# Four transformer blocks on one core: scores of two pairs of heads issued together, and the experts' first matrix one chunk further ahead of the second

## The chip, the core and the metric

The kernel runs on one core of a Trainium2 chip. It has five engines that run their own instruction queues and meet at semaphores: TensorE (PE in the profile; its weight loads are PEld), VectorE (DVE), ScalarE (ACT), GpSimd (POOL) and SyncE (SP), which issues the DMAs here. The metric is the device time of one execution in microseconds. Less is better.

## What is computed

The input x is 8 sequences of 256 tokens with 288 features, and a condition vector for each sequence. Four blocks follow one another. Blocks 0 and 1 are transformer blocks, block 2 rotates each token in a subspace of 64 dimensions by a matrix that depends on the condition, block 3 is a transformer block whose MLP is a mixture of four experts, of which each token uses two. The kernel computes all four experts for all tokens and weights them with cw, which is 0 for those not chosen.

```python
def block(x, c):                       # layers 0 and 1; layer 3 has experts in place of the MLP
    m0, m1, m2, m3, m4, m5 = split(silu(c) @ W_ada + b_ada, 6)
    h = layernorm(x) * (1 + m1) + m0
    q, k, v = split(h @ W_qkv + b_qkv) # 16 heads of 18 features
    a = softmax(q @ k.T * 18 ** -0.5)
    x = x + m2 * (a @ v @ W_proj + b_proj)
    h = layernorm(x) * (1 + m4) + m3
    return x + m5 * (gelu(h @ W_fc1 + b_fc1) @ W_fc2 + b_fc2)   # 288 -> 1152 -> 288

# block 2: x + (x U R - x U) U^T, U from a QR of P, R = expm(skew matrix of the condition)
# layer 3: hmid = gelu(x @ w1[e] + b1[e]); eo = hmid @ w2[e] + b2[e]; x + m5 * sum_e cw[e] * eo[e]
```

## The kernel before

**Units and rounds.** A unit is one sequence in one transformer layer, 24 in all (u = 0 to 23). A round r (from -1 to 24) does the attention of unit t = r, the MLP of unit m = r - 1, and the start of the attention of unit n = r + 1, woven into each other. The weave is written out by hand, once for each engine: each engine's block has its own loop over r with the same steps in its own order, and semaphores tie them. In layer 2 (rounds 17 to 24, which is block 3) the MLP of a round is expert 0, and a small matmul (gate) finds the experts' logits. In rounds 0 to 10 the steps of a QR decomposition lie between (beside), from round 3 on those of the matrix exponential too, in rounds 11 and 12 what follows from the QR, and in rounds 14 to 21 the rotation of block 2.

**Precision.** Most matmuls are made of three or so passes over a high and a low part of each operand: split_mm has 7 matmuls for one 128-column piece of fc1 (three for each of two row blocks and one for the rest and the bias).

**PSUM.** All 8 banks form one ring: fill takes the next bank and makes TensorE wait until what was in that bank 8 takes ago has been drained by ScalarE or VectorE. So the order in which TensorE's block calls fill sets which bank each result gets.

**The first part of a round.** by_feature(t, k) computes queries and keys by feature; ScalarE (qk_high) and VectorE (low) split them into a high and a low part. put(t, k) moves them by placing matmuls into a bank, from which ScalarE copies them into stack_q (k = 0 to 3) and stack_k (k = 4 to 7); put(t, 6) and what follows needs VectorE's low(t, 2). scores(t, p) computes the scores of heads 2p and 2p + 1 in four matmuls of 54 rows: the two heads lie in the two halves of the array's rows and go to two banks. For even p it waits until the stacks of p and p + 1 are there (put p/2 and 4 + p/2). VectorE takes the row maxima of each head out of its bank (maxima, L1753). max_rows(t) transposes all maxima (bank mT, L691, at L430) once all 16 are there; they go over a DMA into the stacks as a row, and only then scores_T, the transposed scores for the softmax, can start. Between these lie ln_transposes(m, 1), which VectorE's norm_x feeds, VectorE's split_h(m, 1), which fc1 of the MLP needs, and fc1 itself in five chunks (layer_fc1(m, 0) to (m, 4); chunk 4 is half as long). Each chunk is drained by two gelus on ScalarE (L1390) into g_hi and gf, and VectorE's split (L1802) makes g_lo of them.

**The experts' stage.** After the rounds come 25 units (MIX): expert 0 of the last sequence, whose first matrix round 24 has done, then experts 1, 2 and 3 for 8 sequences each. For each unit TensorE goes through five chunks; for each chunk it adds two 128-token halves of the second matrix (fc2_part: 12 matmuls of 288 columns, 6 for chunk 4, two more for the bias at chunk 0) into two banks, and then computes the same chunk of the first matrix of the next unit (14 matmuls, 7 for chunk 4). After chunk 4 VectorE reads the two banks, weighted and gated (L1978), and adds them to x (L1985).

Of the kernel before, what the change touches and what calls it, by code (L numbers as in the profile page):

```python
# [94 lines left out]
def cond_seq(nc, a, out):  # L95
    with ExitStack() as ctx:
# [301 lines left out]
        def mix_key(i):  # L398

            return ("mix",) + MIX[i] if i else NU - 1  # L400
# [25 lines left out]
        def _(pe):  # L426
# [209 lines left out]
            def put(u, k):  # L636

                kind = 0 if k < 4 else 2
                empty(pe, ring(u, f"qk{2 * k // 3 // 2}"))
                empty(pe, ring(u, f"qk{(2 * k + 1) // 3 // 2}"))  # L640
                d = fill(u, f"pl{k}")
                for m in range(2):
                    pair = 2 * k + m
                    grp, j = pair // 3, pair % 3
                    rows = QK_ROWS if pair < 15 else 2 * D
                    for part, c in ((qk_hi, kind), (qk_lo, kind + 1)):
                        last = mm(d.t[:, m * S:(m + 1) * S], lhsT=place[0:rows, j, c, :],  # L647
                                  rhs=part[0:rows, grp // 2 % 2, grp % 2 * S:(grp % 2 + 1) * S], start=(c == kind), stop=(c != kind))
                last.then_inc(d.filled, 1)
# [4 lines left out]
            def by_feature(u, k):  # L654

                if k == 0:
                    pe.wait_ge(h_ready[0], u + 1)
                    pe.wait_ge(w_lo["qkv"], 2 * (layer_of(u) + 1))
                d = fill(u, f"qk{k}")
                for g in range(2):  # L660
                    a_ = (2 * k + g) * QK_ROWS
                    b_ = a_ + QK_ROWS
                    last = split_mm(d.t[0:b_ - a_, g * S:(g + 1) * S], weight(wqkv_hi, wqkv_lo, wqkv_c, a_, b_), h_of(0))
                last.then_inc(d.filled, 1)
# [8 lines left out]
            def scores(u, p):  # L673

                if p % 2 == 0:
                    for k in (p // 2, 4 + p // 2):
                        empty(pe, ring(u, f"pl{k}"))
                ds = [fill(u, f"s{2 * p + hd}") for hd in range(2)]
                for j in range(TT):
                    for hd in range(2):  # L680
                        lo = BROW * hd
                        ins = mm(ds[hd].t[:, j * S:(j + 1) * S], lhsT=stack_q[lo:lo + HR, p, j * P:(j + 1) * P],  # L682
                                 rhs=stack_k[lo:lo + HR, p, :], start=True, stop=True)
                        if j == TT - 1:
                            ins.then_inc(ds[hd].filled, 1)
# [145 lines left out]
            for r in range(-1, NU + 1):  # L831
                t, m, n = units_of(r)
                if r == 0:
                    pe.wait_ge(pin_in, 16)
                    d = fill("pin", "T")
                    for k in range(3):
                        last = transpose(d.t[0:RD, k * 96:(k + 1) * 96], pin[:, k, :], 96)
                    last.then_inc(d.filled, 1)
                    ada_layer(1)
                    ada_layer(2)  # L840
                    pe.wait_ge(consts_pool, N_POOL_CONSTS)
                    pe.wait_ge(consts_dve, 2)
                mlp = m is not None
                rot = rotated_in(r)
                if t is not None:
                    put(t, 0)
                    put(t, 4)
                    scores(t, 0)
                    scores(t, 1)
                    beside(r, 0)  # L850
                    put(t, 1)
                    put(t, 5)
                    scores(t, 2)
                    put(t, 2)
                    by_feature(t, 2)
                    scores(t, 3)
                    beside(r, 1)
                if m is not None:
                    ln_transposes(m, 1)
                if t is not None:  # L860
                    put(t, 6)
                    put(t, 3)
                    scores(t, 4)
                    put(t, 7)
                    scores(t, 5)
                if m is not None:
                    if m >= 2 * NB:
                        gate(m)
                    layer_fc1(m, 0)
                if t is not None:  # L870
                    scores(t, 6)
                if mlp:
                    layer_fc1(m, 1)
                if t is not None:
                    scores(t, 7)
                if mlp:
                    layer_fc1(m, 2)
                if t is not None:
                    max_rows(t)
                    beside(r, 2)  # L880
                if mlp:
                    layer_fc1(m, 3)
                    layer_fc1(m, 4)
                if t is not None:
                    scores_T(t, 0)
                    scores_T(t, 1)
                if mlp and r < NU:
                    layer_fc2(m, 0)
                if rot is not None:
                    rotate(rot, "xT")  # L890
                if t is not None:
                    scores_T(t, 2)
                    scores_T(t, 3)
                    beside(r, 3)
                    attend(t, 0)
                if t is not None:
                    scores_T(t, 4)
                    scores_T(t, 5)
                    attend(t, 1)
                if n is not None:  # L900
                    ln_transposes(n, 0)
                if t is not None:
                    scores_T(t, 6)
                    scores_T(t, 7)
                if rot is not None:
                    rotate(rot, "z")
                if t is not None:
                    attend(t, 2)
                    beside(r, 4)
                    attend(t, 3)  # L910
                if n is not None:
                    by_feature(n, 0)
                if rot is not None:
                    rotate(rot, "rot")
                if t is not None:
                    row_sums(t)
                if n is not None:
                    by_feature(n, 1)
                    values(n)
                if t is not None:  # L920
                    beside(r, 5)
                    spread_sums(t)
                if mlp and r < NU:
                    layer_fc2(m, 1)
                if t is not None:
                    project(t)

            for i, (e, b) in enumerate(MIX):
                ws = sets[e % 2]
                after = MIX[i + 1] if i + 1 < len(MIX) else None  # L930
                pe.wait_ge(w_lo["w2"], 2 * (3 + e))
                ds = [fill(mix_key(i), f"fc2_{j}") for j in range(TT)]
                for k in range(5):
                    pe.wait_ge(g_ready, 5 * (NU - 1 + i) + k + 1)
                    for j in range(TT):
                        ins = fc2_part(ds[j], j, [k], g_hi, g_lo, ws.w2_hi, ws.w2_lo, ws.b2)
                        if k == 4:
                            ins.then_inc(ds[j].filled, 1)
                    if after:
                        e2, b2 = after  # L940
                        nx = sets[e2 % 2]
                        tok = slice(S * b2, S * (b2 + 1))
                        if k == 0:
                            if b2 == 0:
                                pe.wait_ge(w_lo["w1"], 2 * (3 + e2))
                            pe.wait_ge(m_in[b2], 48)
                        fc1(mix_key(i + 1), k, (nx.w1_hi, nx.w1_lo, nx.w1_c),
                            ([m_hi[:, q, tok] for q in range(2)], [m_lo[:, q, tok] for q in range(2)], m_c[:, tok]))


        @block.sync
# [294 lines left out]
        def _(act):  # L1246
# [246 lines left out]
            for i, (e, b) in enumerate(MIX):  # L1493
                if i == 0:
                    high_w2(3, x2_hi, x2_raw)
                if b == 2 and 0 < e < NE - 1:
                    to = sets[(e + 1) % 2]
                    high_with_bias("w1", 3 + e, to.w1_hi, to.w1_raw, to.w1_c_raw, x_tmp)
                    high_w2(3 + e, to.w2_hi, to.w2_raw)
                if i + 1 < len(MIX):  # L1500
                    for k in range(5):
                        gelus(mix_key(i + 1), k, g_hi, gf)


# [500 lines left out]
```

## Time and profile before

| | |
|---|---|
| median of 3 runs | 1948.45 us (1946.40 to 1952.27) |
| profiled execution | 1945.5 us, its span 1943.7 us |
| mean granted TensorE clock of it | 0.947 |
| TensorE busy | 1696.0 us (87%) |
| VectorE busy | 1048.0 us (54%) |
| ScalarE busy | 868.6 us (45%) |
| GpSimd busy | 295.4 us (15%) |
| rounds | about 84 to 1535 us, each 51 to 69 us long |
| experts' stage | about 1545 us to the end |

A profile is one execution; the three runs tell how much executions differ. Starts are microseconds from the start of the span. A matmul in a stream starts 0.12 us (256 columns) or 0.13 us (288 columns) after the one before, though each lasts 0.28 to 0.30 us, since they overlap. The wait shown in brackets behind an instruction is the idle time of its engine ahead of it, and what ended it.

### The profile page before, as it was taken

To read this page: it belongs to the slowest core of one execution; us is meant where nothing else is said; L and a number is where in the kernel's file an instruction comes from. 1 tells how busy PE (TensorE), PEld (TensorE's weight loads), DVE (VectorE), ACT (ScalarE), POOL (GpSimd) and SP (SyncE) were. 2 spreads that over 40 slices of the span, in tenths; PEclk is the share of its full clock that TensorE was granted. 3 is DMA by queue.
4 is the path that set the end of the run, shared out by engine and by line. 5 is a ranking of instruction groups with operands and counts; after the bars stand their busy time and mean duration, and the time that the engine had idled before them with its cause. 6 is when DMAs were issued, how large, how long until landed. Compare 5 with 4: busy or idle time off the path is not lost.

```text
span 1943.7 us, 35013 instructions
## 1 busy us (share of the span) xinstructions
PE 1696.0 (87%) x14072; PEld 1444.6 (74%) x14072; DVE 1048.0 (54%) x2215; ACT 868.6 (45%) x1692; POOL 295.4 (15%) x673
## 2 busy tenths in 40 slices
PE   5988888888887888889898989999988799999998
PEld 4746666667666767677777778777777699999998
DVE  2256766667566765566556666655556542242222
ACT  1155455554455445444545653444554443343332
POOL 2032333334443343000000000000000000000000
PEclk9688999999999898899999988999999799999999
DMA  9200000000001100000000110000001430200001
GB/s 238 82 2 9 8 7 8 2 8 7 30 4 48 35 8 2 7 7 7 8 29 12 51 38 20 20 12 12 19 20 54 137 84 10 71 10 10 16 28 31
DMA packets 40877, 58.99 MB, mean 30 GB/s; under 512 B 5000, under 2 KB 34595, under 8 KB 40720
## 3 DMA queue, kind: packets, MB, share of 16 engines
q1 hardware_dynamic: 40720, 56.77, 10.6%
q8 instruction: 115, 1.88, 0.4%
q14 instruction: 42, 0.34, 0.1%
HBM read 48.88 MB, written 7.48 MB: 29 GB/s over the span
## 4 chain that ended last, share of the span: by engine, by line
PE 58%; DVE 20%; ACT 11%; issue 8%; POOL 1%; DMA 1%; POOLq 0%; SPq 0%; DVEq 0%; ACTq 0%
PE bank L443 19%; PE bank L771 13%; PE bank L745 4%; PE bank L647 4%; ACT pT L1376 4%; DVE mx L1753 3%; PE bank L462 3%; PE bank L682 3%; PE bank L716 2%; DVE g_lo L1802 2%; ACT g_hi L1390 2%; DVE inv L1759 2%; PE bank L430 2%; ACT gf L1390 2%; PE bank L701 2%
## 5 line engine op out<-in xcount | busy, mean ns | idle before, releaser
L1802 DVE TENSOR_TENSOR g_lo<-gf,g_hi 128x512 fp32r<-128x512 f32 (+1 forms) x240 | 155.5, 658 | 340.7 <-ACT gf L1390 340.6
L1390 ACT ACTIVATE g_hi<-bank 128x512 fp32r<-128x512 f32 (+1 forms) x240 | 133.7, 557 | 372.3 <-PE bank L443 371.0
L1753 DVE TENSOR_REDUCE mx<-bank 128x2 f32<-128x512 f32 x384 | 243.8, 680 | 36.0 <-PE bank L682 36.0
L1376 ACT ACTIVATE pT<-bank 128x512 f32<-128x512 f32 x384 | 197.5, 618 | 47.1 <-PE bank L701 46.5
L1141 POOL TENSOR_TENSOR rstd<-var_eps,mhalf 128x2 f32<-128x2 f32 x48 | 37.8, 788 | 933.2 <-DVE var_eps L1711 933.2
L771 PE MATMUL bank<-w_hi,g_hi 128*128 128x288 f32 x576 | 173.7, 302 | 0.0
L771 PE MATMUL bank<-w_lo,g_hi 128*128 128x288 f32 x576 | 173.7, 302 | 0.0
L771 PE MATMUL bank<-w_hi,g_lo 128*128 128x288 f32 x576 | 173.1, 301 | 0.0
L1359 ACT ACTIVATE stack_q<-bank 119x512 fp32r<-119x512 f32 x96 | 57.3, 597 | 257.5 <-PE bank L647 257.3
L682 PE MATMUL bank<-stack_k,stack_q 54*128 54x256 f32 x768 | 101.5, 334 | 55.1 <-ACT stack_q L1359 36.9
L443 PE MATMUL bank<-h_hi,w_hi 128*128 128x256 f32 x432 | 137.9, 319 | 0.0
L1390 ACT ACTIVATE gf<-bank 128x512 f32<-128x512 f32 (+1 forms) x240 | 132.7, 553 | 0.0
L443 PE MATMUL bank<-h_hi,w_lo 128*128 128x256 f32 x432 | 127.5, 295 | 0.0
L443 PE MATMUL bank<-h_lo,w_hi 128*128 128x256 f32 x432 | 127.0, 294 | 0.0
L682 PEld LDWEIGHTS bank<-stack_k,stack_q 54*128 54x128 f32 x768 | 67.7, 198 | 79.6 <-ACT stack_q L1359 45.7
L647 PE MATMUL bank<-qk_hi,place 108*128 108x256 f32 (+1 forms) x384 | 116.7, 329 | 3.0 <-DVE mx L1753 2.0
L716 PE MATMUL bank<-pT,vaug 128*32 128x256 f32 x1536 | 106.5, 397 | 12.9 <-ACT pT L1376 10.9
L771 PEld LDWEIGHTS bank<-w_hi,g_hi 128*128 128x128 f32 x576 | 112.4, 195 | 0.0
L771 PEld LDWEIGHTS bank<-w_lo,g_hi 128*128 128x128 f32 x576 | 112.2, 195 | 0.0
L771 PEld LDWEIGHTS bank<-w_hi,g_lo 128*128 128x128 f32 x576 | 112.1, 195 | 0.0
L1731 DVE CAST h_hi<-hf_ab 128x512 fp32r<-128x512 f32 x48 | 20.5, 427 | 156.3 <-ACT hf_c L1344 155.4
L647 PE MATMUL bank<-qk_lo,place 108*128 108x256 f32 (+1 forms) x384 | 102.9, 293 | 0.0
(319 smaller groups left out, 4696.9 us busy)
## 6 DMA issues: line engine op xcount, KB each, us to landing
gates<-gate_rows SPq DMA_DIRECT2D x72, 144.0 KB, 3.3
w_raw<-in_L_cond_w SPq DMA_DIRECT2D x3, 1296.0 KB
w_raw<-in_L_cond_w SPq DMA_DIRECT2D x3, 1152.0 KB
x_raw<-in_L_cond_w SPq DMA_DIRECT2D x2, 1296.0 KB
x<-in_x SPq DMA_DIRECT2D x1, 2304.0 KB, 17.2
x_raw<-in_L_cond_w SPq DMA_DIRECT2D x2, 1152.0 KB
out_x<-x SPq DMA_DIRECT2D x8, 288.0 KB, 2.4
wrot<-in_L_cond_W SPq DMA_DIRECT2D x1, 2268.0 KB
```

Source lines behind the costliest of these rows:

```text
L443: last = mm(dst, lhsT=l_, rhs=r_, start=(k == 0), stop=(k == len(passes) - 1))
L462: last = mm(dst, lhsT=w_ if feature else c_, rhs=c_ if feature else w_, start=(k == 0), stop=(k == 2))
L647: last = mm(d.t[:, m * S:(m + 1) * S], lhsT=place[0:rows, j, c, :], rhs=part[0:rows, grp // 2 % 2, grp % 2 * S:(grp % 2 + 1) * S], start=( ...
L682: ins = mm(ds[hd].t[:, j * S:(j + 1) * S], lhsT=stack_q[lo:lo + HR, p, j * P:(j + 1) * P], rhs=stack_k[lo:lo + HR, p, :], start=True, stop ...
L716: last = mm(d.t[32 * k:32 * k + 32, g % 2 * S:(g % 2 + 1) * S], lhsT=vaug[:, j, HG * g + k, :], rhs=pT[:, g % 2, k, j * S:(j + 1) * S], st ...
L745: last = mm(d.t[:, 0:C], lhsT=o[:, g, j * P:(j + 1) * P], rhs=w_[:, g, :], start=(k == 0), stop=(k == len(passes) - 1))
L771: last = mm(d.t[:, 0:C], lhsT=g_[:, m, j * P:(j + 1) * P], rhs=w_[:, m, :], start=False, stop=(m == HF - 1 and g_ is g_lo_))
L1359: nc.scalar.activation(dst, src, ACT.Copy).then_inc(d.drained, 1)
L1376: nc.scalar.activation(pT[:, g % 2, h % HG, :], d.t[:, :], ACT.Exp, scale=SCALE).then_inc(d.drained, 1)
L1390: last = nc.scalar.activation(dst[:, 2 * k:2 * k + n, :].rearrange("p m s -> p (m s)"), d.t[:, 0:n * S], ACT.Gelu_apprx_tanh)
L1753: v.tensor_reduce(mx[:, hd, p, :], d.t[:, :].rearrange("p (j s) -> p j s", j=TT), AX.X, ALU.max, negate=True)\
L1802: v.tensor_tensor(lo, f, f32(hi), ALU.subtract).then_inc(g_ready, 1)
```

## The change

In the rounds, TensorE's order of the same steps: scores(t, 2) goes behind by_feature(t, 2), next to scores(t, 3); put(t, 7) goes ahead of scores(t, 4), so that scores 4 and 5 follow one another; layer_fc1(m, 1) goes ahead of scores(t, 6), so that 6 and 7 do. The orders of the other engines stay.

In the experts' stage, the chunk of the first matrix that follows chunk k of the second is now chunk k + 1 of the next unit, and after chunk 4 it is chunk 0 of the unit after next; chunk 0 of the first expert unit goes ahead of the loop. Since g_hi of a chunk may only be overwritten when the second matrix has read it, ScalarE waits, ahead of the gelus of a chunk, for the next chunk of the first matrix, or at chunk 4 for the second matrix of the unit before.

```diff
                     put(t, 1)
                     put(t, 5)
-                    scores(t, 2)
                     put(t, 2)
                     by_feature(t, 2)
+                    scores(t, 2)
                     scores(t, 3)
...
                     put(t, 6)
                     put(t, 3)
+                    put(t, 7)
                     scores(t, 4)
-                    put(t, 7)
                     scores(t, 5)
                 if m is not None:
                     if m >= 2 * NB:
                         gate(m)
                     layer_fc1(m, 0)
+                    layer_fc1(m, 1)
                 if t is not None:
                     scores(t, 6)
-                if mlp:
-                    layer_fc1(m, 1)
-                if t is not None:
                     scores(t, 7)
...
+            def mix_fc1(i, k):
+                e, b = MIX[i]
+                ws = sets[e % 2]
+                tok = slice(S * b, S * (b + 1))
+                if k == 0:
+                    if b == 0:
+                        pe.wait_ge(w_lo["w1"], 2 * (3 + e))
+                    pe.wait_ge(m_in[b], 48)
+                fc1(mix_key(i), k, (ws.w1_hi, ws.w1_lo, ws.w1_c),
+                    ([m_hi[:, q, tok] for q in range(2)], [m_lo[:, q, tok] for q in range(2)], m_c[:, tok]))
+
+            mix_fc1(1, 0)
             for i, (e, b) in enumerate(MIX):
...
-                    if after:
-                        e2, b2 = after
...
-                        fc1(mix_key(i + 1), k, (nx.w1_hi, nx.w1_lo, nx.w1_c),
-                            ([m_hi[:, q, tok] for q in range(2)], [m_lo[:, q, tok] for q in range(2)], m_c[:, tok]))
+                    i2, k2 = (i + 1, k + 1) if k < 4 else (i + 2, 0)
+                    if i2 < len(MIX):
+                        mix_fc1(i2, k2)
...
                 if i + 1 < len(MIX):
                     for k in range(5):
+                        full(act, ring(mix_key(i + 1), f"fc1_{k + 1}") if k < 4 else ring(mix_key(i), "fc2_1"))
                         gelus(mix_key(i + 1), k, g_hi, gf)
```

## Rows read from the trace of the kernel before

**Rows 1.** The page: busy time, share of the span and instructions of each engine.
```profile
PE 1696.0 (87%) x14072; PEld 1444.6 (74%) x14072; DVE 1048.0 (54%) x2215; ACT 868.6 (45%) x1692; POOL 295.4 (15%) x673
```
**Rows 2.** Waits, whole span: who waited <- for whom: us in total, times, longest.
```profile
PE bank L682 <- ACT stack_q L1359: 36.9, 44, 0.9
...
PE bank L430 <- DVE mx L1753: 27.4, 24, 3.1
...
PE bank L767 <- DVE tmp L1978: 21.5, 24, 0.9
```
**Rows 3.** Timeline, one boundary of expert units: start, duration, engine, line, instruction, [wait].
```profile
1638.86 0.29 PE L443 MATMUL bank<-m_c,x_c 98*128 98x256 f32 x1
...
1639.19 0.60 ACT L1390 ACTIVATE g_hi<-bank 128x512 fp32r<-128x512 f32 x1 [2.17 <-PE bank L443]
...
1639.79 0.28 PE L443 MATMUL bank<-m_hi,x_hi 128*128 128x256 f32 x1
...
1640.31 0.69 DVE L1802 TENSOR_TENSOR g_lo<-gf,g_hi 128x512 fp32r<-128x512 f32 x1 [2.57 <-ACT gf L1390]
...
1640.51 0.28 PE L443 MATMUL bank<-m_c,x_c 98*128 98x256 f32 x1
...
1640.92 0.94 DVE L1978 SCALAR_TENSOR_TENSOR tmp<-bank,cw,gates 128x288 f32<-128x288 f32 x2
...
1641.68 0.37 PE L767 MATMUL bank<-b,ones_all 128*128 128x288 f32 x1 [0.89 <-DVE tmp L1978]
```
**Rows 4.** Windows (length, busy, PEclk, DMA): rounds 19 and 20, the experts' stage.
```profile
1241.65:1297.18 55.53, 50.71 (x436) 41.71 (x435) 34.47 (x80) 27.71 (x53) 1.75 (x2) 1.00 0.06 18
1297.18:1357.38 60.20, 55.10 (x436) 45.84 (x435) 34.57 (x80) 27.72 (x53) 1.75 (x2) 0.91 0.06 17
...
1545.30:1939.60 394.30, 372.51 (x2914) 367.96 (x2912) 131.71 (x234) 137.62 (x256) 0.00 (x0) 1.00 0.14 39
```
**Rows 5.** Timeline of VectorE in round 13.
```profile
908.07 0.76 DVE L1720 TENSOR_SCALAR xn<-x,mv,rstd 128x288 f32<-128x288 f32 x2
908.74 1.28 DVE L1753 TENSOR_REDUCE mx<-bank 128x2 f32<-128x512 f32 x2
910.17 0.69 DVE L1740 TENSOR_TENSOR qk_lo<-bank,qk_hi 108x512 fp32r<-108x512 f32 x1
...
912.13 0.43 DVE L1731 CAST h_hi<-hf_ab 128x512 fp32r<-128x512 f32 x1
...
913.40 0.48 DVE L1734 SCALAR_TENSOR_TENSOR h_c<-h_c,neg_h,hf_c 96x256 fp32r<-96x256 f32 x1
...
917.94 1.28 DVE L1753 TENSOR_REDUCE mx<-bank 128x2 f32<-128x512 f32 x2
919.63 0.69 DVE L1802 TENSOR_TENSOR g_lo<-gf,g_hi 128x512 fp32r<-128x512 f32 x1 [0.41 <-ACT gf L1390]
920.24 1.28 DVE L1753 TENSOR_REDUCE mx<-bank 128x2 f32<-128x512 f32 x2
```
**Rows 6.** Timeline of TensorE in round 13.
```profile
903.95 0.74 PE L682 MATMUL bank<-stack_k,stack_q 54*128 54x256 f32 x8 [0.84 <-ACT stack_q L1359]
...
906.67 0.50 PE L682 MATMUL bank<-stack_k,stack_q 54*128 54x256 f32 x4 [0.84 <-ACT stack_q L1359]
907.10 0.39 PE L647 MATMUL bank<-qk_hi,place 108*128 108x256 f32 x1
907.32 0.28 PE L647 MATMUL bank<-qk_lo,place 108*128 108x256 f32 x1
...
911.02 0.39 PE L647 MATMUL bank<-qk_hi,place 108*128 108x256 f32 x1
...
914.25 0.39 PE L443 MATMUL bank<-h_hi,w_hi 128*128 128x256 f32 x1
...
921.78 0.27 PE L430 MATMUL bank<-ident,mx 128*32 128x128 f32 x1 [1.00 <-DVE mx L1753]
```
**Rows 7.** Timeline of VectorE in round 6.
```profile
465.13 1.40 DVE L1570 SCALAR_TENSOR_TENSOR qa<-qu,q,qa 64x251 f32<-64x251 f32 x1 [0.29 <-POOL q L1191]
...
469.48 0.43 DVE L1731 CAST h_hi<-hf_ab 128x512 fp32r<-128x512 f32 x1 [1.16 <-ACT hf_c L1344]
```

More of the change, by code:

```diff
@@ L926, in _ @@
                     project(t)
+            def mix_fc1(i, k):
[9 more added lines that the diff above has]
+            mix_fc1(1, 0)
             for i, (e, b) in enumerate(MIX):
                 ws = sets[e % 2]
-                after = MIX[i + 1] if i + 1 < len(MIX) else None
                 pe.wait_ge(w_lo["w2"], 2 * (3 + e))
@@ L938, in _ @@
                             ins.then_inc(ds[j].filled, 1)
-                    if after:
-                        e2, b2 = after
[L941 to L946, printed above, removed]
-                        fc1(mix_key(i + 1), k, (nx.w1_hi, nx.w1_lo, nx.w1_c),
-                            ([m_hi[:, q, tok] for q in range(2)], [m_lo[:, q, tok] for q in range(2)], m_c[:, tok]))
+                    i2, k2 = (i + 1, k + 1) if k < 4 else (i + 2, 0)
+                    if i2 < len(MIX):
+                        mix_fc1(i2, k2)
         @block.sync
```

## The prediction

> **What bounds the kernel now.** I read the page first: TensorE is busy for most of the span and no other engine comes near it [rows 1]. So a microsecond counts only where TensorE stands still, or where it pays for something other than streaming. Next came the table of waits, for what TensorE waits on [rows 2]. Three of its lines touch the change: the bias matmul that opens an expert's second matrix waits 24 times on VectorE's gated read (L1978); the score matmuls (L682) wait on ScalarE's copies into the stacks; and the transposed maxima (L430) wait 24 times on VectorE's last maximum. Then the timelines of one boundary between two units of the experts' stage [rows 3] and of one attention round, round 13 (put(t, 0) at 902.00 us) [rows 5, 6], and last the granted clock by stretch [rows 4]. The two halves of the change sit in two stages with different limits: the experts' stage is TensorE plus one short stall per unit at a clock of 1.00, the first 20 us of a round are a chain through VectorE.
>
> **Part 1, the experts' stage: one chunk more between second matrices.** The ring has 8 banks, a unit takes 7 of them, so the second accumulator of the next unit (fc2_1) gets the bank in which fc2_0 of this unit lies, and has to wait until VectorE has read it. In the order of before, 6 matmuls of fc2 chunk 4 and 7 of fc1 chunk 4 stand in between. In [rows 3] the last matmul of fc1 chunk 3 starts at 1638.86 and lasts 0.29; ScalarE starts its two gelus at 1639.19, VectorE the split at 1640.31, and the gated read at 1640.92; one such read is about half of the 0.94 us of the two, so the bank is free near 1641.43, and TensorE starts at 1641.68. TensorE had been through with the 7 matmuls, which start 0.12 us apart from 1639.79 to 1640.51. The gap is 1.17 us where 0.12 would do: 1.05 us lost, 24 times [rows 2], 25.2 us in all.
>
> In the new order the stretch after fc2 chunk 4 holds chunk 0 of the unit after next, 14 matmuls, and chunk 4 goes ahead of it. What releases VectorE's chain stays where it was: the gelus of chunk 3 wait now for fc1 chunk 4, which has the place in the order that chunk 3 had. So the bank is again free for TensorE at 1641.68 on that clock, and TensorE comes to it at 1639.79 + 14 x 0.12 = 1641.47. What is late next is the same read, by 0.21 us. At 23 boundaries that leaves 4.8 us. At the last one there is no unit after next: TensorE comes at 1639.79 and waits 1.9 us. Saved: 25.2 - 4.8 - 1.9 = 18.5 us. The bounds: no stall left at the 23 gives 23.3 us; 0.2 us more at each (the added wait, a later read) gives 13.9 us. I take 18.5, since each term is a row of this very chain.
>
> The added wait on ScalarE asks for the filling of the next chunk, or for chunk 4 of fc2_1; the latter is sooner than the 7 matmuls it replaces. Behind it on ScalarE stand the next gelus and, in one unit of an expert, the copies of the next expert's weights; behind those VectorE's splits. TensorE needs a split chunk only a unit later, after some 100 matmuls, which covers all of it. The first chunk of the first expert unit now goes ahead of fc2 of the last layer unit; if its tokens were not back from memory, TensorE would lose at most the 14 matmuls of fc2 chunk 0 that used to cover this, 14 x 0.13 = 1.9 us. I take 0, and keep 1.9 for the range. No DMA is moved; SP's weight loads wait for chunks at the same ends of units.
>
> **Part 2, the rounds: pairs of scores together.** What this removes on TensorE: seven stretches of score matmuls become four. Eight of them take 0.74 us, four 0.50 [rows 6], so joining two stretches of four saves 0.26; and the matmul behind a stretch takes 0.22 to its successor (907.10 to 907.32) where 0.12 is usual, so one exit less saves 0.10 more. That is 0.36 us a joint, 1.1 us a round, 26 us in 24 rounds. It removes a wait too: scores(2) waits 0.84 us for the stacks right after put(t, 5) [rows 6]; now put(t, 2) and by_feature(t, 2), 18 matmuls, stand in between.
>
> Does this reach the end of the stretch? That end is the transposed maxima (921.78), which wait for VectorE's last maximum: 1.00 us here [rows 6], and 24 times in all [rows 2]. VectorE works almost without a break from 908.07 through norm_x, maxima(2), low and maxima(3) to split_h at 912.13 [rows 5]. I went through round 13 in the new order, with these durations:
> - scores(2) starts at 907.9 and not 906.67, yet maxima(2) only comes up on VectorE at 908.74. Nothing lost. low(t, 2) no longer waits for by_feature: 909.94 and not 910.17. put(t, 6), which needs low and reached TensorE with no wait at 911.02, now waits for it until 910.9. The time won in front is spent here.
> - split_h follows maxima(3): 911.75 and not 912.13, so h is ready at 913.5 + 0.26 = 913.76, where 0.26 is the step from VectorE to TensorE seen at the end (921.52 to 921.78). fc1 chunk 0 starts there and not at 914.25 [rows 6], where it followed scores(5) directly. Gain 0.5.
> - Its gelus end at 916.7, the split at 917.4. maxima(6) now waits for scores(6) behind two chunks: 913.76 + 28 x 0.12 + 0.2 + 0.5 = 917.8, a new wait of 0.3. It starts there and not at 917.94. The second split, which waited 0.41 [rows 5], comes at 918.95, the last maxima end at 920.8, the transposition starts at 921.1 and not at 921.78.
>
> So 0.7 us of a plain round at full clock. What follows (the shift rows, transposed scores, fc2) hangs on that point and moves with it. Bounds: 0 if VectorE's new wait grows, 1.1 if TensorE set the pace. Five rounds (12 to 16) at 0.7, and 0.3 for round 11: 3.8 us. In rounds 17 to 23 the gate matmuls lie between scores(5) and fc1, so TensorE has less to wait for; I take 0.6: 4.2 us. In rounds 0 to 10 the QR steps lie across: VectorE's update waits for GpSimd and lasts 1.40 us beside it, and split_h then waits 1.16 us for ScalarE behind the next QR step on TensorE [rows 7]. None of these moves; only fc1's start gains the step from 0.11 us after h is ready. I take 0.1 each, between -0.2 (maxima(2) now starts 0.5 us later, ahead of the update) and 0.3: 1.1 us. Sum 9.1 us, bounds about -2 and 26.
>
> The 26 is what a page would give: the Trainium skill, TensorEngine Tiling (Array Packing), Key Properties, says that changing the tiling mode drains the engine. The traces agree that a stretch of half-array matmuls costs at entry and exit (0.10 us at the exit).
>
> **The sum.** 18.5 + 9.1 = 27.6 us. The profiled execution took 1945.5 us (span 1943.7, 1.8 around it), so 1917.9 by its own time. The median of the runs shown is 2.95 above it, so I predict 1921.0 for the median.
>
> **The rivals.**
> - *TensorE sets the pace of the rounds.* Then all 26 us come through: 1948.45 - 18.5 - 26 = 1904. For it: TensorE's share [rows 1] and the waits that go. Against: put(t, 6) and the transposed maxima both end on VectorE. Chance 0.12.
> - *The rounds give nothing.* Four maxima in a burst and the later scores(6) eat what fc1 wins: 1948.45 - 18.5 = 1930. For it: the new wait of 0.3 us, and a wait at put(t, 6) that was not there. Chance 0.18.
> - *The experts' boundary finds another wait of the same length*, say the added one putting off the gelus and with them the gated read, which stands behind the split: 1948.45 - 9 = 1939. Against: the release keeps its place. Chance 0.06.
> - *Slower: the clock.* Rounds 19 and 20 do the same work; the one at a granted clock of 1.00 takes 55.5 us, the one at 0.91 takes 60.2 [rows 4], 4.7 us between them. Place: TensorE's idle before the transposed maxima, which grows from 1.0 to about 1.4 us as the work in front shrinks, with new short waits at put(t, 6) and fc1. If seven more rounds fall to 0.91, 33 us go against 27.6: 1954. It decides from six rounds on. Against: the experts' stage has 24 stalls of 1.17 us and keeps 1.00 [rows 4], and the early waits of the round shrink. Chance 0.06. The Trainium skill (TensorE: Matmul & The Clock Gate, A second HAM failure mode: psum-queue depth-cycling) tells of a kernel whose short idles between bank uses made the clock oscillate; the experts' stage here does not show it.
>
> **How the numbers follow.** The forecast, 1912 to 1930 on its own, has 0.55; 0.03 is for what I don't see. Round by round the clock can shift by a step or two either way, some 9 us. The range of 8 in 10 takes in the first two rivals and leaves out the third and fourth: 1902 to 1936. About 0.3% (6 us) is what a measurement can tell from no change. Faster by more: 0.89; within: 0.06; slower: 0.05.
>
> **What would show it.** At the experts' boundaries the gap before L767 falls from 1.17 to about 0.33 us, still ended by L1978, and a unit takes 0.84 us less; the last boundary shows about 1.9. In round 13 scores(2) no longer waits for ScalarE, score matmuls come in four stretches of eight, put(t, 6) waits for low, and put(t, 0) to the transposed maxima takes 19.1 in place of 19.8 us. I am wrong if that stretch shrinks by over 1 us (TensorE's pace) or not at all, or if clocks of rounds move by more than a few hundredths.

## The result and the profile after

| | before | after |
|---|---|---|
| median of the runs on this chip (4 each) | 1950.36 us (1946.4 to 1954.25) | 1918.48 us (1915.48 to 1922.27) |
| profiled execution, its span | 1945.5, 1943.7 us | 1922.27, 1920.5 us |
| mean granted TensorE clock over the span | 0.947 | 0.937 |

The ratio is 0.9839, interval 0.982 to 0.9857: 31.9 us less by the medians. The profiled execution of after is the slowest of its four, so the two profiles differ by 23.2 us only. The mean clock fell although the kernel got faster, and the sections below follow that up. From the page of after, the line of busy times and the granted clock in 40 slices, against [rows 1]:

```profile
PE 1690.9 (88%) x14072; PEld 1450.5 (76%) x14072; DVE 1045.7 (54%) x2215; ACT 866.8 (45%) x1692; POOL 291.3 (15%) x673
PEclk9687999889888988999999989999999899999999
```

TensorE does as many matmuls as before in about the same busy time; what went is idle time, and some of what it won was paid back in the early slices. All line numbers of the other engines are two or three higher now (the gated read is L1981, the row maxima L1756, the QR step's update L1573). By stage, from the first TensorE instruction of one stretch to that of the next (a round counts from its put(t, 0)):

| stretch | before | after | difference | predicted |
|---|---|---|---|---|
| rounds 1 to 10 | 634.79 | 656.43 | +21.6 | -1.0 |
| rounds 11 to 16 | 335.14 | 326.11 | -9.0 | -3.8 |
| rounds 17 to 22 | 350.82 | 336.59 | -14.2 | -3.6 |
| experts' stage, from its first matmul (before: the first fc2; after: the chunk that now goes ahead of it) to the end of the last | 394.0 | 373.7 | -20.4 | -18.5 |

In these two profiles rounds 1 to 22 together gave 1.6 us only, and the 20.4 us of the experts' stage are most of their difference; another 3.1 us lie between put(23, 0) and that stage, and 1.8 were lost ahead of round 1.

**The experts' boundary.** The timeline of one boundary after, to be held against [rows 3], and then the last one:

```profile
1617.40 0.28 PE L443 MATMUL bank<-m_c,x_c 98*128 98x256 f32 x1
...
1617.73 0.60 ACT L1392 ACTIVATE g_hi<-bank 128x512 fp32r<-128x512 f32 x1 [1.34 <-PE bank L443]
...
1618.33 0.28 PE L443 MATMUL bank<-m_hi,x_hi 128*128 128x256 f32 x1
...
1618.85 0.69 DVE L1805 TENSOR_TENSOR g_lo<-gf,g_hi 128x512 fp32r<-128x512 f32 x1 [1.73 <-ACT gf L1392]
...
1619.45 0.94 DVE L1981 SCALAR_TENSOR_TENSOR tmp<-bank,cw,gates 128x288 f32<-128x288 f32 x2
...
1619.89 0.28 PE L443 MATMUL bank<-m_c,x_c 98*128 98x256 f32 x1
...
1620.22 0.37 PE L767 MATMUL bank<-b,ones_all 128*128 128x288 f32 x1
...
1908.49 0.30 PE L767 MATMUL bank<-b,ones_all 128*128 128x288 f32 x1
```

Fourteen matmuls now run from 1618.33 to 1619.89, where seven did, and the bias matmul follows 0.33 us behind the last. The gated read still releases it: from the start of the read to L767 are 0.76 us before and 0.77 after. In the waits the row of L767 [rows 2] is gone. A unit takes 15.24 us where it took 16.08. At the last boundary nothing waits.

**A plain round.** TensorE, then VectorE, in round 13 of after, which begins at 919.09; compare [rows 6] and [rows 5]:

```profile
921.04 0.74 PE L682 MATMUL bank<-stack_k,stack_q 54*128 54x256 f32 x8 [0.83 <-ACT stack_q L1361]
...
925.00 0.89 PE L682 MATMUL bank<-stack_k,stack_q 54*128 54x256 f32 x8
...
927.81 0.36 PE L647 MATMUL bank<-qk_hi,place 108*128 108x256 f32 x1 [0.62 <-DVE qk_lo L1743]
...
930.61 0.39 PE L443 MATMUL bank<-h_hi,w_hi 128*128 128x256 f32 x1 [0.46 <-DVE h_c L1737]
...
938.01 0.27 PE L430 MATMUL bank<-ident,mx 128*32 128x128 f32 x1 [1.28 <-ACT gf L1392]
```
```profile
925.84 1.28 DVE L1756 TENSOR_REDUCE mx<-bank 128x2 f32<-128x512 f32 x2
...
934.67 1.29 DVE L1756 TENSOR_REDUCE mx<-bank 128x2 f32<-128x512 f32 x2 [0.28 <-PE bank L682]
...
936.48 1.28 DVE L1756 TENSOR_REDUCE mx<-bank 128x2 f32<-128x512 f32 x2
```

scores(2) and scores(3) are one stretch of eight without a wait; put(t, 6) now waits 0.62 us for low; fc1 starts 11.52 us into the round where it started at 12.25; maxima(6) has its new wait of 0.28; the transposed maxima come at 18.92 instead of 19.78. Their row names ScalarE's gelu as what ended the wait, but the weight load of the same instruction, at 937.98, names VectorE's last maximum; that one ends at 937.76, 0.25 us ahead of the transposition, where the step was 0.26 before. So it is still VectorE that this point waits for. In the waits the scores' row against ScalarE fell from 44 to 24 occurrences [rows 2]:

```profile
PE bank L502 <- DVE qa L1573: 40.3, 19, 2.9
...
PE bank L682 <- ACT stack_q L1361: 20.1, 24, 0.8
```

The other line of these two is the one that grew: TensorE's wait for a QR step, 26.6 us in 21 occurrences before.

**A QR round.** TensorE's second QR step in round 6, which begins at 455.89 before and at 469.80 after; first before:

```profile
466.58 0.63 PE L502 MATMUL bank<-qa,ident 64*64 64x251 f32 x2 [1.25 <-DVE qa L1570]
...
471.59 0.39 PE L443 MATMUL bank<-h_hi,w_hi 128*128 128x256 f32 x1
```

and after:

```profile
477.20 0.74 PE L682 MATMUL bank<-stack_k,stack_q 54*128 54x256 f32 x8
...
480.50 1.09 PE L502 MATMUL bank<-qa,ident 64*64 64x251 f32 x2 [2.56 <-DVE qa L1573]
...
487.58 0.58 PE L443 MATMUL bank<-h_hi,w_hi 128*128 128x256 f32 x1
```

The step itself keeps its place, 10.69 us into the round before and 10.70 after; only TensorE's idle ahead of it went from 1.25 to 2.56 us. And then everything is slow: the step takes 1.09 us and not 0.63, and fc1 starts 17.78 us into the round and not 15.70. The windows (length, busy time and count by engine, granted clock, DMA share, GB/s) of the 8 us behind the step's release, before and after:

```profile
466.49:474.49 8.00, 7.37 (x61) 5.78 (x62) 6.27 (x14) 6.09 (x12) 4.61 (x9) 1.00 0.00 0
```
```profile
480.40:488.40 8.00, 7.90 (x42) 5.96 (x43) 5.02 (x12) 5.18 (x10) 4.19 (x9) 0.50 0.00 0
```

At a granted clock of 0.50, the lower of its two levels (1.2 GHz), 42 matmuls go through where 61 did. In rounds 2 to 10 this idle grew by 0.7 to 1.8 us each, to between 1.95 and 2.94; rounds 2 and 4 to 8 take 2 to 4.3 us more each (round 1 takes 3.0 more too, but not in e2 below, which has the same rounds; 3, 9 and 10 differ by 0.4 or less).

### The profile page after: what moved, and what is told of

Its sections match the earlier page's. It is cut to its first block, busy times and chain, and to the rows that moved or that the text cites. A ratio compares the mean times of both kernels' runs of the same rounds, so it can differ in the third digit from the quotient of the medians.

```text
span 1920.5 us, 35133 instructions
## 1 busy us (share of the span) xinstructions
PE 1690.9 (88%) x14072; PEld 1450.5 (76%) x14072; DVE 1045.7 (54%) x2215; ACT 866.8 (45%) x1692; POOL 291.3 (15%) x673
## 4 chain that ended last, share of the span: by engine, by line
PE 62%; DVE 21%; ACT 9%; issue 6%; POOL 1%; DMA 1%; SPq 0%; POOLq 0%; DVEq 0%; ACTq 0%
PE bank L443 22%; PE bank L771 14%; PE bank L745 4%; ACT pT L1378 4%; DVE mx L1756 4%; PE bank L647 3%; PE bank L462 3%; PE bank L716 3%; PE bank L682 2%; DVE inv L1762 2%; PE bank L430 2%; PE bank L701 2%; DVE o_lo L1777 2%; DVE g_lo L1805 1%; DVE o_sb L1774 1%
## 5 line engine op out<-in xcount | busy, mean ns | idle before, releaser
L1756 DVE TENSOR_REDUCE mx<-bank 128x2 f32<-128x512 f32 x384 | 243.7, 681 | 51.6 <-PE bank L682 51.6
L1734 DVE CAST h_hi<-hf_ab 128x512 fp32r<-128x512 f32 x48 | 20.4, 425 | 158.7 <-ACT hf_c L1346 158.7
L682 PE MATMUL bank<-stack_k,stack_q 54*128 54x256 f32 x768 | 82.7, 317 | 25.9 <-ACT stack_q L1361 20.1
L443 PEld LDWEIGHTS bank<-h_hi,w_hi 128*128 128x128 f32 x432 | 90.5, 209 | 9.7 <-DVE h_c L1737 2.7
```

The source lines that it names most:

```text
L443: last = mm(dst, lhsT=l_, rhs=r_, start=(k == 0), stop=(k == len(passes) - 1))
L1756: v.tensor_reduce(mx[:, hd, p, :], d.t[:, :].rearrange("p (j s) -> p j s", j=TT), AX.X, ALU.max, negate=True)\
```

## The experiments

**The halves, one at a time.** First the theory that the two parts add, and that the loss in the QR rounds belongs to the second. e1_mix_only is the kernel after with the rounds' order of before:

```diff
                     put(t, 5)
+                    scores(t, 2)
                     put(t, 2)
                     by_feature(t, 2)
-                    scores(t, 2)
                     scores(t, 3)
...
-                    put(t, 7)
                     scores(t, 4)
+                    put(t, 7)
                     scores(t, 5)
...
-                    layer_fc1(m, 1)
                 if t is not None:
                     scores(t, 6)
+                if mlp:
+                    layer_fc1(m, 1)
```

> The rounds in the order of before, the experts' stage as changed. Theory (the experts' stage gives the larger part by itself): in the two profiles this stage went from 394.0 to 373.7 us, so this kernel takes about 1950 - 20 = 1930 us, and its rounds 0 to 22 take what they took before (1385 us from put(0, 0) to put(23, 0)). Rival (the two parts lean on each other, as the rounds end earlier or later and the experts' first tokens and weights come with them): the stage saves less than 17 us.

Measured: 1927.46 us against 1947.19, ratio 0.9884 (0.9829 to 0.9939), 19.7 us less; a unit takes 15.24 us. e2_rounds_only is before with the rounds' order of after, the same lines the other way:

```diff
-                    scores(t, 2)
                     put(t, 2)
                     by_feature(t, 2)
+                    scores(t, 2)
...
+                    put(t, 7)
                     scores(t, 4)
-                    put(t, 7)
...
+                    layer_fc1(m, 1)
                 if t is not None:
                     scores(t, 6)
-                if mlp:
-                    layer_fc1(m, 1)
```

> The rounds as changed, the experts' stage of before. Theory (the rounds' part splits in two: rounds 1 to 10 lose some 23 us, rounds 11 to 22 win about as much): within 6 us of before, 1944 to 1952, with rounds 4 to 8 at 64 to 68 us and rounds 18 to 21 at 54 to 56. Rival (what rounds 4 to 8 lost in the one profile is a chance alignment): rounds 4 to 8 at 59 to 65 us, as before, and the whole about 20 us under before.

Measured: 1938.45, ratio 0.9939 (0.991 to 0.9969), 8.7 us less, and so below the 1944 to 1952 expected; the loss in the QR rounds is there. The two sum to 28.4 where both together gave 31.9: they add, within the intervals. Rounds 6, 7 and 8 take 68.18, 68.13 and 68.16 us, as in after (68.17, 68.17, 68.15), and the window behind round 6's second QR step is that of after to 0.01 us:

```profile
474.39:482.39 8.00, 7.90 (x42) 5.95 (x43) 5.02 (x12) 5.17 (x10) 4.20 (x9) 0.50 0.00 0
```

So the slow rounds 6 to 8 are no chance of one execution: they come with the order.

**Is it the order in these rounds alone?** e3_old_in_qr is the kernel after, with the whole block of steps twice: in the order of before up to round 10, in its own behind it.

```diff
+                if r <= 10:
...
+                        put(t, 5)
+                        scores(t, 2)
+                        put(t, 2)
+                        by_feature(t, 2)
+                        scores(t, 3)
...
+                else:
...
+                        put(t, 5)
+                        put(t, 2)
+                        by_feature(t, 2)
+                        scores(t, 2)
+                        scores(t, 3)
```

> The changed kernel with the order of before in rounds 0 to 10, where the QR steps lie. Theory (the new order loses there, since it gathers TensorE's waits into one ahead of the second QR step, and the clock falls): rounds 1 to 10 come back to 635 us from 659, the whole takes about 1895 us, under both kernels. Rival (chance): 1915 to 1922 as the changed kernel.

Measured: 1899.0 (1896.01 to 1901.0), ratio 0.974 (0.9696 to 0.9783), 19.5 us below after; rounds 1 to 10 take 633.37 us. That the order costs these rounds is settled, but not that TensorE's idle is what lowers the clock.

**Is it the idle?** e4_fill_idle keeps the order of after everywhere and only gives TensorE something to do in that idle: 16 matmuls of 256 columns into the bank that the QR step overwrites next.

```diff
-                wait(pe, qr_rows, k)
-                d = fill(("qr", k), "row")
+                if k % HOOKS == 1:
+                    d = fill(("qr", k), "row")
+                    for _ in range(16):
+                        mm(d.t[:, 0:2 * P], lhsT=spread[:, 0, :], rhs=spread[:, 0:2, :].rearrange("p g s -> p (g s)"), start=True, stop=True)
+                    wait(pe, qr_rows, k)
+                else:
+                    wait(pe, qr_rows, k)
+                    d = fill(("qr", k), "row")
```

> The changed kernel; ahead of the wait for the second QR step of a round TensorE runs 16 matmuls of 256 columns into the bank of that step, whose results are overwritten. Nothing else moves. Theory (the loss of rounds 4 to 8 is the clock after the 2.6 us idle): the granted clock of their first 20 us goes from 0.75 to 0.9 or more, each gets back 2 to 3 us, the whole takes 1900 to 1908 us. Rival (the chain through VectorE and GpSimd is later by itself, the clock only follows): the 1.9 us of matmuls hide in the wait or add to it, the rounds keep 68 us, the whole 1918 to 1925 us.

Measured: 1891.71 (1885.49 to 1896.68), ratio 0.9702 (0.9655 to 0.9749): 26.8 us below after, for added work, and below the 1900 to 1908 expected too. Round 6 (from 458.47), TensorE's timeline and the window behind the step:

```profile
465.86 0.74 PE L688 MATMUL bank<-stack_k,stack_q 54*128 54x256 f32 x8
466.53 2.17 PE L503 MATMUL bank<-spread 128*128 128x256 f32 x16
...
469.17 0.63 PE L508 MATMUL bank<-qa,ident 64*64 64x251 f32 x2 [0.47 <-DVE qa L1579]
```
```profile
469.07:477.07 8.00, 7.42 (x65) 6.29 (x66) 6.40 (x15) 6.12 (x12) 4.61 (x9) 1.00 0.01 2
```

The QR step starts 10.70 us into the round, as it did in after, released by the same update: no step of the chain in front of it moved. With the idle filled the clock stays at 1.00, the step takes 0.63 us, and the round's transposed maxima come at 22.80 us instead of 26.21. So it is with every round: in e4, and in e7 and e8 below, which all have matmuls in this idle, the 8 us behind the second QR step are at 1.00 in each of rounds 1 to 10. The clock is what costs these rounds, and TensorE's idle is what lowers it.

**Which of the three moves?** e5_scores2_back puts scores(2) alone back in its old place in all rounds and leaves the other two pairs together; e6_scores2_only moves scores(2) alone. Both have the experts' stage of after. The edit of e5, against after:

```diff
                     put(t, 5)
+                    scores(t, 2)
                     put(t, 2)
                     by_feature(t, 2)
-                    scores(t, 2)
```

and of e6, against e1_mix_only:

```diff
                     put(t, 5)
-                    scores(t, 2)
                     put(t, 2)
                     by_feature(t, 2)
+                    scores(t, 2)
```

> The changed kernel with one move undone in all rounds: scores(t, 2) right behind put(t, 5) again; the other two pairs stay together. Theory (this move alone takes the wait of 0.84 us for the stacks away from there and lengthens the idle ahead of the second QR step, so it alone costs rounds 4 to 8): rounds 4 to 8 reach the transposed maxima after 22 to 25 us as before and not after 25.5 to 26.9; rounds 13 to 16 lose the part of their gain that low and split_h had, half of 0.86 us; the whole about 1900 us. Rival (the other two pairs cost as much in the QR rounds): rounds 4 to 8 stay at 25.5 us or more.

> The experts' stage as changed, in the rounds only the first move: scores(t, 2) next to scores(t, 3), the other two pairs as before. Theory: rounds 4 to 8 as slow as in the changed kernel (25.5 us or more to the transposed maxima), rounds 13 to 16 gain 0.4 us against 19.8; the whole about 1925 to 1932 us. Rival: rounds 4 to 8 as before (22 to 23 us), so that the loss comes from the other two.

Measured: e5 1906.17 (1904.77 to 1914.54), ratio 0.9778 (0.9721 to 0.9835), where about 1900 was expected; e6 1944.82, ratio 0.9971 (0.9942 to 1.0). So e6 can't be told from before, although its experts' stage is that of e1: moved alone, scores(2) costs 17 us against e1's 1927.46, and takes back nearly all that the experts' stage gives. The 1925 to 1932 expected were a miss; 25.3 us are lost in rounds 1 to 10 of the profile (637.84 in e1). The parts by stretch, from the profiles, in us:

| | rounds 1 to 10 | rounds 11 to 16 | rounds 17 to 22 | round 13, to the transposed maxima | round 20, the same |
|---|---|---|---|---|---|
| before | 634.79 | 335.14 | 350.82 | 19.78 | 25.88 |
| e6: scores(2) moved alone | 663.17 | 326.42 | 353.75 | 19.37 | 23.94 |
| e5: the two others alone | 629.56 | 333.77 | 334.66 | 19.36 | 20.48 |
| after: all three | 656.43 | 326.11 | 336.59 | 18.92 | 20.11 |

Three things follow. The loss in the QR rounds is scores(2)'s: the other two moves alone lose nothing there, and in e6 the idle ahead of round 6's second QR step is 2.54 us, in e5 it is 1.25 as before. (Not every round of e6 is slow: round 8 reaches the transposed maxima after 23.14 us, as before, where 25.5 or more was expected.) The gain of a plain round is 0.4 from each half, and the halves add. And the gain of rounds 17 to 22 is in these profiles mostly a gain in clock, and comes with the other two pairs. The window of a gate round's first 20 us (round 20) in before, in e6, in e5 and in after:

```profile
1297.20:1317.20 20.00, 17.84 (x119) 15.38 (x118) 14.02 (x36) 8.96 (x15) 0.69 (x1) 0.79 0.16 47
```
```profile
1318.83:1338.83 20.00, 18.12 (x128) 15.88 (x127) 15.32 (x39) 9.13 (x15) 0.69 (x1) 0.83 0.16 47
```
```profile
1287.76:1307.76 20.00, 17.54 (x150) 15.44 (x148) 17.49 (x42) 10.85 (x19) 0.69 (x1) 1.00 0.16 47
```
```profile
1307.39:1327.39 20.00, 17.30 (x150) 15.34 (x148) 17.66 (x43) 11.29 (x19) 0.69 (x1) 1.00 0.16 47
```

By windows of 2 us, the clock of round 20 drops to 0.50 twice in before (4 to 8 and 14 to 22 us into the round) and once in e6 (12 to 20 us); in e5 and in after it stays at 1.00. (It is not the order alone: e3 and e4 have the order of after in this round, and there the clock drops from 12 to 16 us.) Why is open. In e6 TensorE waits 0.62 us at put(t, 6) and 0.35 at scores(4) not long before; in e5 neither wait is there; but in after the first of the two is, and the clock holds.

**A control, and the other engine at the boundary.** Do such matmuls help a kernel whose idle does not lower the clock? e8_fill_old_order is e1 with eight of them, not 16, at the same place. And e7_gated_first asks what holds the last 0.33 us at the boundary: it is e4 with VectorE's gated read ahead of the split of chunk 3 instead of behind it. e8 has the lines of e4 with one difference:

```diff
+                    for _ in range(8):
```

and e7, against e4, in VectorE's block, where the gated read stands between the two:

```diff
-                    for k in range(4):
+                    for k in range(3):
                         mix_split_g(i + 1, k)
...
-                    mix_split_g(i + 1, 4)
+                    for k in (3, 4):
+                        mix_split_g(i + 1, k)
```

> A control: the rounds in the order of before and the experts' stage as changed, with 8 matmuls of 256 columns (some 0.95 us) in the wait ahead of the second QR step, which is 0.6 to 1.9 us long there. Theory (the matmuls help where the clock falls, and only there): rounds 2 to 4 and 6 to 8, whose first 20 us had the full clock, reach the transposed maxima after 22.2 to 23.2 us as before, within 0.3; rounds 1, 5, 9 and 10 may gain up to 4 us each; the whole 1912 to 1928 us. Rival (the matmuls help in another way, as by holding the engine's queue ready): rounds 4 and 6 to 8 gain 0.5 us or more too.

> The kernel with 16 matmuls in the idle ahead of the second QR step, and in the experts' stage one change on VectorE: the gated read of fc2 goes ahead of the split of chunk 3 and not behind it. Theory (the bank of fc2_0, drained by that read, is what is left of the stall): the read starts some 0.8 us sooner, the 0.21 us go at 23 boundaries, a unit takes 15.03 us in place of 15.24, 4.8 us in all: about 1887 us. Rival (the 0.33 us before L767 are the price of going from one matrix to the next, or of another bank): a unit stays at 15.24 us, the whole at 1892.

Measured: e8 1919.61 (1915.1 to 1924.39), ratio 0.9838. Put(t, 0) to the transposed maxima takes in rounds 4, 6, 7 and 8 22.64, 23.22, 23.18 and 23.14 us, in e1 22.21, 23.20, 23.17 and 23.14: no gain where the clock had held. Only in rounds 9 and 10, where e1's was down, it went from 30.95 to 28.52 and from 26.91 to 23.13. Rounds 1 to 10 together take 636.37 us, 637.84 in e1. The matmuls show no worth of their own. e7: 1880.42 (1876.53 to 1885.18), ratio 0.9638 (0.9583 to 0.9694). Its boundary:

```profile
1602.16 0.94 DVE L1987 SCALAR_TENSOR_TENSOR tmp<-bank,cw,gates 128x288 f32<-128x288 f32 x2 [1.47 <-PE bank L777]
1603.02 1.02 DVE L1811 TENSOR_TENSOR g_lo<-gf,g_hi 128x512 fp32r<-128x512 f32 x2
...
1603.60 0.30 PE L773 MATMUL bank<-b,ones_all 128*128 128x288 f32 x1
```

The read now starts 1.44 us ahead of the bias matmul, which starts without a wait; a unit takes 14.95 us (15.03 was expected), 0.29 less than 15.24, 6.7 us over 23. So the gated read was indeed what was late next, and the whole of what was left. (By the medians e7 is 11.3 us below e4; in the profiles rounds 0 to 22 differ by another 6.9 us, which this edit does not touch: that much can lie between two executions of the same rounds.)

**Towards a better kernel.** e10_order_only adds no matmul: the gated read first, and scores(2) in its old place up to round 10. e9_fill_two is that with 8 and 12 matmuls ahead of the second and the fifth QR step of a round. Beside e7's order on VectorE, e9 has (and e10 has the first part of it alone)

```diff
+                    if r <= 10:
+                        scores(t, 2)
                     put(t, 2)
                     by_feature(t, 2)
-                    scores(t, 2)
+                    if r > 10:
+                        scores(t, 2)
...
+                if k % HOOKS in (1, 4):
+                    d = fill(("qr", k), "row")
+                    for _ in range(8 if k % HOOKS == 1 else 12):
```

> The changed kernel with scores(t, 2) right behind put(t, 5) in rounds 0 to 10 only, VectorE's gated read ahead of the split of chunk 3, 8 matmuls into the wait ahead of the second QR step of a round, and 12 into the wait of 1.7 us ahead of the fifth (between the attended values of groups 2 and 3), results overwritten. Theory (a wait of 1.7 us there lowers the clock of what follows, as it did ahead of the second step): rounds 3 to 8 take 60 to 62 us in place of 63 to 65, the whole about 1866 us. Rival (behind the fifth step the clock does not fall by that wait): rounds 3 to 8 as in the kernel without it, 63 to 65 us, the whole about 1878.

> The same without any added matmul: the changed kernel with scores(t, 2) right behind put(t, 5) in rounds 0 to 10 only and the gated read ahead of the split of chunk 3. Theory (each round takes what it took in the kernel with the same order there): rounds 0 to 10 about 699 us, rounds 11 to 22 about 661, a unit of the experts 14.95: about 1885 us. Rival (rounds hang on one another through the clock, so that these sums don't hold): more than 8 us off.

Measured: e9 1876.22 (1874.51 to 1881.58), ratio 0.965 (0.9615 to 0.9686), the lowest median here, though by the ratio to before it can't be told from e7; e10 1890.84 (1882.67 to 1896.01), ratio 0.9713 (0.9675 to 0.975). Rounds 1 to 10 take 617.76 us in e9 and 632.33 in e10. e9 lies nearer to the rival's 1878 than to the theory's 1866, and it is not below e7 beyond the noise: that the slow stretches left in the QR rounds hang on the idle ahead of the fifth step held in about half of them. Against e7, which has no matmuls there, rounds 2 and 7 gained 2.9 us and rounds 5, 9 and 10 0.8 to 1.4; rounds 6 and 8 gained nothing, and 1, 3 and 4 took 0.2 to 0.4 more. That is no clean comparison, since e7 also has scores(2) in its new place and 16 matmuls, not 8, ahead of the second step. What lowers the clock in rounds 6 and 8 was not tried. e10 lies 6 us above its 1885, within its bounds.

## Why the prediction came out as it did

It said 1921.0 (1902 to 1936), and the median is 1918.48. The total is near, but of its two terms only one is near for the stated reason.

**The experts' stage, 18.5 us: the mechanism held, and the size was 20.4.** The release kept its place, the read is late next, the gap fell to the 0.33 us that was forecast, a unit to 15.24 by 0.84 as forecast, and the added wait on ScalarE cost nothing that shows. One step failed: "At the last one there is no unit after next: TensorE comes at 1639.79 and waits 1.9 us". There is no wait there. Without a chunk of a 26th unit one call of fill is missing, so the ring stands one bank further back, and the last unit's second accumulator gets the bank of an fc1 chunk that ScalarE has long read. The prediction counted matmuls at that boundary and not banks. Without the 1.9 its sum is 20.4, which is what this stage gave in the profiles (e1 by its medians: 19.7). e7 confirms the cause of what was left.

**Plain rounds, 0.7 us each: held, step by step.** Scores(2) without a wait, put(t, 6) waiting for low, fc1 at its new place, the new wait of 0.3 at maxima(6): all are in the rows above, and rounds 13, 14 and 16 gained 0.85 to 0.86 each to the transposed maxima, somewhat more than forecast. In round 15 that stretch is 2.3 us shorter, but a fall of the clock later in the round leaves 0.15 of it.

**QR rounds, 0.1 each: this is the step that failed.** "None of these moves; only fc1's start gains" is true of the places: the second QR step starts where it did, to 0.01 us in round 6. What was left out is where TensorE's saved time goes when the next thing has a fixed place. Scores(2)'s wait of 0.84 us and the joint of 0.36 lie in front of that step, 1.2 us in all by the sizes of round 13; the idle ahead of it grew by 1.3. Time that had been spread in two short waits is now one idle of 2.56 us, and behind it the clock was 0.50 for 8 us. Rounds 1 to 10 lost 21.6 us in the profiles, where 1.0 had been forecast as gained. e4 shows that it is the idle (filled, the loss is gone with the chain unmoved), e5 and e6 that scores(2) brings it, e8 that the matmuls alone do nothing. The Trainium skill (TensorE: Matmul & The Clock Gate, Why this matters for your kernels) warns against long idle of TensorE between bursts of matmuls, because the clock then falls back. The QR rounds agree in the direction but not in the length: the clock fell behind idles of 1.95 to 2.60 us (rounds 2 and 4 to 8), shorter than those it warns of.

The prediction did have the clock as a rival, at 0.06, but looked for it at "TensorE's idle before the transposed maxima". That idle grew to 1.28 us, about as it had said, and did nothing that the rows show. Its evidence against was weaker than it looked: the 1.17 us of the 24 stalls in the experts' stage count from one start to the next, and the idle in each is 0.89 us [rows 3]. That this leaves the clock at 1.00 says nothing of an idle of 2.56 us.

**Gate rounds, 0.6 each: too small.** In round 19, where the clock was 1.00 before too [rows 4], the transposed maxima come at 20.11 us instead of 21.48: 1.4 us. In rounds 18, 20 and 21 the clock had been lower in before, and there it is 4 to 6 us: 25.88 to 20.11 in round 20. But rounds 17 and 22 did not gain: there the clock is lower in after, and they come at 27.88 instead of 25.20 us and at 21.56 instead of 21.49. Rounds 17 to 22 gave 14.2 us where 3.6 had been forecast, and round 12 another 4.4 in the same way, both by clock for the most part.

**So the rounds' 9.1 us came near by chance**: e2 measured 8.7 for them, and in the profiles they are +21.6 in the QR rounds and -23.3 in rounds 11 to 22, two sums of which the prediction had neither. What the prediction said would prove it wrong, clocks of rounds that move by more than a few hundredths, is what happened, in both directions: round 4 went from 1.00 to 0.89, round 12 from 0.94 to 1.00.

## What to carry to other kernels

When a change takes short waits off an engine, look for the next instruction with a fixed place: the time does not vanish but gathers as one idle ahead of it, and on TensorE that can cost more in clock than the waits cost (here 1.2 us of waits became one idle, and rounds 4 to 8 took 2 to 4.3 us more). Before the change, list TensorE's idles in front of such points with what they will be after it; where one grows, leave that move out there (e10; e5 leaves it out everywhere, e3 all three in these rounds) or fill the idle (e4). For a ring of banks, count fills and not matmuls to see whose bank comes next, at the last unit too.

## What was not expected of the hardware

- Work that nobody reads made the kernel faster: 16 matmuls of 2.2 us together, once in each of eleven rounds and laid into idle time, took 26.8 us off the time of after.
- Many of the clock's falls repeat. Rounds 6 to 8 take the same 68.1 to 68.2 us in two kernels that differ in the experts' stage alone, and the five gate rounds of e6 reach the transposed maxima at 23.93 to 23.95 us each. Others do not: rounds 3 and 4 take 58.35 and 59.43 us in before, and 61.30 and 61.86 in e1, which has the same order there.
- The length of the idle alone does not tell the price: round 3 of after has an idle of 2.02 us and lost 0.4, round 4 one of 1.95 and lost 4.3. In round 8 of e6 the clock held 1.00 through an idle of 2.54, and in round 9 of before three idles of 1.15 to 1.30 us within 8 us went with a clock of 0.50 for 13.7 us. What else decides is open.
